# Two-layer vision tower on one Trainium2 core: the attention stage with centred rows, tiles of three sequences and ternary weights by rounding

## What was changed

It does six things.

1. `rms_w` is multiplied into the weights for queries, keys, values and gates: four ScalarE instructions ahead of the first expert. The two gains per half on the activations are gone.
2. The eight head products of the first half take the centred rows, before the norm. VectorE evicts them and multiplies by the root in the same instruction (`s_qkd`); ScalarE copies the spread root to SBUF for it (`root_row`). The rows times the root go to another buffer (`xa`), for tokens and gates. Squares and spreads of both halves stand between the head products; `ln_pair` is gone, and with it 25 of the 27 fillers.
3. Attention goes in six tiles: 108, 108 and 72 tokens in each half. Score and turned buffers move. All second-half heads stand in round 0, and turn(0) behind them.
4. `ternary` adds and takes off a constant that rounds to whole numbers, with a minimum of 1, and a third instruction takes the maximum with -1 and writes float32r. The pass over w1 stands ahead of the first softmax, the pass over w2 behind `softmax_out(0)`.
5. The first expert's `down` waits for its chunks one by one.
6. ScalarE's second-round body moves to the end of its program, and the branch hint is gone.

```diff
-AT = 2 * S
-NAT = T // AT
+AT = 3 * S
+ATILES = ((0, AT), (AT, AT), (2 * AT, NT - 2 * AT), (NT, AT), (NT + AT, AT), (NT + 2 * AT, NT - 2 * AT))
+NAT = len(ATILES)
+GATE_COLUMN = (0, 1, 4, 2, 3, 5)
+WHOLE = 12582912.0
...
-            return (2, 3, 4, 7)[q % 4] if q < 8 else (4, 7)[q % 2]
+            return (2, 3, 4, 7, 0)[q % 5] if q < 8 else (4, 7)[q % 2]
...
             def down(c, x):
                 i = x % 2
                 pe.wait_ge(s_dnw[c][i], 16 * (x // 2 + 1))
-                pe.wait_ge(ps[c]["act"], (x + 1) * KI)
                 if x >= 1:
+                    pe.wait_ge(ps[c]["act"], (x + 1) * KI)
                     pe.wait_ge(ps[c]["yt"], x)
                 for m in range(KH):
                     for k in range(KI):
+                        if x == 0 and m == 0:
+                            pe.wait_ge(ps[c]["act"], k + 1)
...
-            ln_pair(LN_ATT, s_add)
-            pe.wait_ge(s_load["wqkv"], 16)
-            pe.wait_ge(s_load["wga"], 16)
...
-                if q % 8 == 0:
-                    pe.wait_ge(s_aff, affine_count(LN_ATT + n))
-                if q == 2:
-                    pe.wait_ge(s_norm, spreads(LN_ATT + 1))
+                if q == 0:
+                    pe.wait_ge(s_wsc, 2 * KH)
+                    pe.wait_ge(s_cen, LN_ATT + 1)
+                if q == 3:
+                    pe.wait_ge(s_cen, LN_ATT + 2)
+                if 5 <= q < 8:
+                    pe.wait_ge(s_qkd, q - 4)
+                if q == 8:
+                    pe.wait_ge(s_norm, spreads(LN_ATT + 1))
+                    pe.wait_ge(s_ge, 1)
+                if q == 9:
+                    pe.wait_ge(s_vgc, 1)
+                if q >= 10:
+                    pe.wait_ge(s_qkc, q - 9)
...
-            for q in range(8):
+            for n in range(2):
+                pe.wait_ge(s_add, n + 1)
+                ln_mean(LN_ATT + n, h[:, :, half(n)])
+            stay_warm(2, 4)
+            heads(0)
+            ln_square(LN_ATT)
+            heads(1)
+            ln_spread(LN_ATT)
+            heads(2)
+            ln_square(LN_ATT + 1)
+            heads(3)
+            heads(4)
+            ln_spread(LN_ATT + 1)
+            for q in range(5, 8):
                 heads(q)
+            pe.wait_ge(s_abs, 2)
+            pe.matmul(bank[:, 1, 8:10], ones[:], asum[:], start=True, stop=True).then_inc(s_absp, 1)
             gates()
             scores(0)
-            pe.wait_ge(s_abs, 2)
-            pe.matmul(bank[:, 7, 0:2], ones[:], asum[:], start=True, stop=True).then_inc(s_absp, 1)
             scores(1)
             tokens(0)
             for t in range(NAT):
-                if t < 2:
-                    for q in range(8 + 4 * t, 12 + 4 * t):
+                if t == 0:
+                    for q in range(8, 12):
                         heads(q)
...
+                if t == 0:
+                    for q in range(12, 16):
+                        heads(q)
+                    turn(0)
                 if t + 1 < NAT:
                     tokens(t + 1)
-                turn(t)
+                if t >= 1:
+                    turn(t)
...
+            sc_.wait_ge(s_load["wqkv"], 16)
+            sc_.wait_ge(s_load["wga"], 16)
+            for k in range(KH):
+                for w in (wqkv, wga):
+                    sc_.activation(w[:, k, :], w[:, k, :], ACT.Identity, scale=vec[:, V_RMS + k:V_RMS + k + 1],
+                                   bias=0.0).then_inc(s_wsc, 1)
             turned(0, 0)
...
-            ahead = sc_.mark_branch_hint_location()
             experts(0)
-            sc_.br_lt(more, 1, on_true="act_on", on_false="act_more").branch_hint(ahead)
+            fork = nc.cur_bb
+            sc_.br_lt(more, 1, on_true="act_on", on_false="act_more")
...
             absolutes(0)
-            for n in range(2):
-                affine(LN_ATT + n, V_RMS, None)
+            sc_.wait_ge(s_bc, spreads(LN_ATT))
+            sc_.activation(root_row, bank[:, spread_bank(LN_ATT), 0:NT], ACT.Copy).then_inc(s_root, 1)
             absolutes(1)
...
+            keep_gates()
+            exponents(0)
+            keep_tokens(0)
+            exponents(1)
             for t in range(NAT):
-                if t < 2:
-                    for q in range(8 + 4 * t, 12 + 4 * t):
+                if t == 0:
+                    for q in range(8, 16):
                         keep_heads(q)
+                    keep_turned(0)
...
+            def keep_heads(q):
+                c, m = q // 4, q % 4
+                dve.wait_ge(s_qk, q + 1)
+                dve.wait_ge(s_root, 1)
+                dve.scalar_tensor_tensor(out=(qt, kt)[c][:, m, half(0)], in0=bank[:, head_bank(q), 0:NT],
+                                         scalar=DH ** -0.5 if c == 0 else 1.0, in1=root_row, op0=ALU.mult,
+                                         op1=ALU.mult).then_inc(s_qkd, 1)
+
+            for n in range(2):
+                ln_center(LN_ATT + n)
+            ln_eps(LN_ATT)
+            ln_norm(LN_ATT)
+            for q in range(3):
+                keep_heads(q)
+            ln_eps(LN_ATT + 1)
+            for q in range(3, 5):
+                keep_heads(q)
+            ln_norm(LN_ATT + 1)
+            for q in range(5, 8):
+                keep_heads(q)
...
-                dve.tensor_scalar(qtmp[:, 0, :], flat, ws[:, c:c + 1], -0.5, ALU.mult, ALU.is_lt).then_inc(s_v, 1)
-                dve.tensor_scalar(qtmp[:, 1, :], flat, ws[:, c:c + 1], 0.5, ALU.mult, ALU.is_gt).then_inc(s_v, 1)
-                chain[0] += 2
-                dve.wait_ge(s_v, chain[0])
-                link(dve, dve.tensor_tensor(q[:].rearrange("p k n -> p (k n)"), qtmp[:, 1, :], qtmp[:, 0, :], ALU.subtract))
+                tmp = qtmp[:, c, :]
+                link(dve, dve.tensor_scalar(tmp, flat, ws[:, c:c + 1], WHOLE, ALU.mult, ALU.add))
+                link(dve, dve.tensor_scalar(tmp, tmp, WHOLE, 1.0, ALU.subtract, ALU.min))
+                link(dve, dve.tensor_scalar(q[:].rearrange("p k n -> p (k n)"), tmp, -1.0, None, ALU.max))
...
             ternary_scale()
+            ternary(0)
             softmax_in(0)
             for t in range(NAT):
                 if t + 1 < NAT:
                     softmax_in(t + 1)
                 softmax_out(t)
-                if t < 2:
-                    ternary(t)
-                if t == 1:
+                if t == 0:
+                    ternary(1)
                     split_shift()
```

More of the change, by code:

```diff
@@ L187, in stat_bank @@
         def stat_bank(i):
+            if i == LN_ATT:
+                return 1
             if LN_GRU <= i < LN_MOE or i % 2 == 0 or i >= LN_OUT:
@@ L1320, in _ @@
                         affine(LN_MLP + 1, V_L1G, V_L1B)
+            sc_.br("act_done")
+            with nc.body("act_more", parent=fork, valid_engines=[mybir.EngineType.Activation]):
+                sc_.wait_ge(s_lturn, 2)
+                experts(1)
+                sc_.br("act_on")
+            nc.switch_bb("act_done")
         @block.vector
```

158 lines of the change are left out of this document (79 added, 79 removed).

## What the kernel has to compute

```
t = rms_norm(layernorm(h)) * rms_w
gates = sigmoid(t @ w_gates)
q, k, v = t @ wq, t @ wk, t @ wv            # 8 heads of 64
attn = softmax(causal(q k^T / 8))           # within one image: 36 tokens
h = h + ((attn v) * gates) @ wo
...
s = 1 / clip(mean(|w|), 1e-5)               # one number for w1, one for w2
wq = clip(round(w * s), -1, 1) / s
```

## The kernel as it stood

| | |
|---|---|
| median of 3 runs | 410.18 us (407.36 to 410.93) |
| the profiled execution's time | 408.69 us |
| its span, first to last instruction | 406.9 us |
| mean granted TensorE clock | 0.975 of full |
| busy: TensorE, its weight loads | 94%, 80% |
| busy: VectorE, ScalarE, GpSimd | 53%, 37%, 21% |
| chain that ended last | TensorE 69%, VectorE 8%, DMA 8%, ScalarE 4% |
| experts, first product to the last spread | 142 to 291 us of the span |
| attention stage, means to next mean | 291.4 to 358.4 us |

### One profiled run, no edit

How to read it: one execution, slowest core, us unless ns; L and a number is a source line. 1 busy time by engine, 2 the same in 40 slices (tenths; PEclk the granted TensorE clock), 3 DMA queues, 4 the chain that set the end, 5 groups by cost and what they waited for, 6 DMA issues and landing times.

```text
span 406.9 us, 6374 instructions
## 1 busy us (share of the span) xinstructions
PE 380.9 (94%) x2421; PEld 323.7 (80%) x2421; DVE 217.2 (53%) x478; ACT 150.1 (37%) x321; POOL 85.9 (21%) x103
## 2 busy tenths in 40 slices
PE   7999999999999995999989999899999889999983
PEld 5787787788778785998979899899877555678983
DVE  0345688777874423424242432426512998525995
ACT  1035665666512402222121212212164434435980
POOL 2013454544511470112020210202010000000001
PEclk9999999999999799999999999999989999989996
DMA  7999998000000126575748567503700000000002
GB/s 229 356 329 293 299 387 300 3 0 2 1 2 2 30 80 206 176 226 143 264 100 308 140 220 223 144 2 62 225 0 2 0 2 2 3 0 2 0 2 61
DMA packets 32020, 49.12 MB, mean 121 GB/s; under 512 B 2128, under 2 KB 29040, under 8 KB 29936
## 3 DMA queue, kind: packets, MB, share of 16 engines
q1 hardware_dynamic: 29840, 46.05, 34.7%
q0 software_dynamic: 2144, 2.60, 4.1%
HBM read 39.00 MB, written 9.64 MB: 120 GB/s over the span
## 4 chain that ended last, share of the span: by engine, by line
PE 69%; DVE 8%; DMA 8%; issue 5%; ACT 4%; SPq 2%; another core or an unknown queue 1%; POOL 1%; DVEq 0%; POOLq 0%
PE bank L649 14%; PE bank L779 14%; PE bank L796 9%; DMA wg<-slots 7%; PE bank L531 6%; PE bank L545 4%; PE bank L597 2%; PE bank L971 2%; PE bank L909 2%; PE bank L630 2%; PE bank L898 2%; PE bank L567 1%; PE bank L851 1%; PE bank L959 1%
## 5 line engine op out<-in xcount | busy, mean ns | idle before, releaser
L779 PE MATMUL bank<-tt,wup 128*128 128x192 f32 x512 | 87.4, 327 | 4.7 <-DVE gru_x L1527 3.4
L779 PEld LDWEIGHTS bank<-tt,wup 128*128 128x128 f32 x512 | 83.0, 190 | 5.5 <-DVE gru_x L1527 3.7
L1525 DVE TENSOR_TENSOR scratch<-bank,scratch 128x192 f32<-128x192 f32 x64 | 22.7, 355 | 89.4 <-ACT scratch L1191 84.5
L451 POOL TENSOR_TENSOR rm<-ve,half_neg 96x3 f32<-96x3 f32 x24 | 21.3, 888 | 154.8 <-DVE ve L1354 131.6
L649 PE MATMUL bank<-gru_x,wg 128*128 128x288 f32 x192 | 50.8, 408 | 0.0
L1191 ACT ACTIVATE scratch<-bank 128x192 f32<-128x192 f32 x64 | 21.1, 331 | 75.1 <-PE bank L779 66.8
L649 PEld LDWEIGHTS bank<-gru_x,wg 128*128 128x128 f32 x192 | 35.5, 190 | 8.8
L501 POOL DMA_INDIRECT mixed<-wg,token x14 | 19.8, 1417 | 107.3 <-DVE wg L1539 105.2
L470 POOL TENSOR_TENSOR sq<-sq 128x288 f32<-128x288 f32 x14 | 26.0, 1857 | 23.8 <-ACT sq L1107 23.8
L545 PEld LDWEIGHTS bank<-mean_h,sq 128*96 128x96 f32 x204 | 20.9, 167 | 3.5 <-ACT sq L1107 0.8
L796 PE MATMUL bank<-gru_x,wdn 128*128 128x192 f32 x128 | 21.9, 329 | 1.3 <-DVE gru_x L1527 1.3
(11 more groups left out here) (223 smaller groups left out, 652.6 us busy)
## 6 DMA issues: line engine op xcount, KB each, us to landing
wup<-w_up SPq DMA_DIRECT2D x8, 2048.0 KB, 8.8
wdn<-w_down SPq DMA_DIRECT2D x8, 1024.0 KB, 6.2
slots<-empty SPq DMA_DIRECT2D x2, 2385.0 KB, 17.7
wg<-w_gru SPq DMA_DIRECT2D x4, 1024.0 KB, 10.8
wup<-w SPq DMA_DIRECT2D x2, 1024.0 KB, 6.8
wg<-slots SPq DMA_DIRECT2D x16, 99.4 KB
xp<-w_qkv SPq DMA_DIRECT2D x1, 1536.0 KB, 16.4
xp<-patches SPq DMA_DIRECT2D x2, 432.0 KB, 6.3
```

Of the source, the lines that this page charges most:

```text
L451: pool.tensor_tensor(root, ve[i % 2][:], half_neg[0:TT, :], ALU.pow).then_inc(s_pow, 1)
L779: last = pe.matmul(bank[:, 2 + m % 4, g * 256:g * 256 + C], wup[i][:, k, g * I + m * P:g * I + (m + 1) * P], xg[i][:, k, :], start=(k == 0 ...
L1525: dve.tensor_tensor(gt[m % 2], bank[:, 2 + m % 4, 0:C], sg[m % 2], ALU.mult).then_inc(s_vact[c], 1)
```

## Measured

New time over old: 0.974, so faster.

The changed kernel takes 398.06 us as the median of its runs (396.6 to 399.47), beside 408.77 for the kernel before on the same chip: ratio 0.974 (0.970 to 0.979), so 10.7 us less. A second set of runs gave 398.7 beside 410.04: ratio 0.976 (0.971 to 0.982), 11.3 us less. Medians are over all executions of a run; the ratios leave out those in a slower state that some executions show. The forecast was 399, and faster. The profiled execution took 398.72 us, with a span of 397.0 at a mean granted clock of 0.974.

What follows compares the result with a forecast made beforehand. TensorE, busy 94% of the span, was taken as the bound. Savings of 4.4 + 3.75 + 0.5 + 0.8 + 1.5 = 10.95, say 11 us, off 410.2 gave 399.2, stated as 399; range 392.5 to 404.5.

Steps and rivals of the forecast that it cites:

- Head products before the root: Attention normalisation: 5.2 us instead of 9.67 from the means, 4.4 us less; then some 0.6 us waiting for gates.
- Six tiles: Attention loop: two token products of 1.88 us fewer, 3.75 us less, and 0.5 us less for gates.
- The waits behind VectorE's first pass: Attention, first ternary pass ahead of the first softmax: head products 9 and 10 wait 0.86 and 0.88 us.
- The ternary pass: VectorE in attention: 3.7 us a pass instead of 4.75, last instruction 1.2 us, at worst 2.3.
- Gains into the weights: ScalarE ahead of the first expert's copy: 3.3 to 4.1 us under 4.72 us of idle time, no change in time.
- The down product by chunks: First expert: the down product starts when the up product ends, 1.5 us less, bounds 0.3 and 1.6.
- The prediction's slower case by the clock: TensorE, attention's first half at 1.2 GHz: would cost 11.3 us, about 411 to 415 us; chance 3%.
- The rival of the hold-up: First expert: ScalarE's late sigmoid no longer held up, 4.6 us less besides the 11, 394 to 395 us; chance 12%.
- Side-by-side products: Attention scores and values: paired products stop paying at 108 rows, 5.2 us more, 404 us; chance 8%.
- no head start: Attention: products of rows not yet normalised wait after all, tiles alone gain, 405 to 407 us; chance 3%.

Runs made afterwards that it cites:

- the second execution: The changed kernel with no edit, profiled a second time; its attention stage took 56.5 us, with no fall of the clock in it.

## Review

### Why the prediction was right, point by point

**Head products before the root.** Forecast 4.4 us less and a new wait of 0.56 ahead of the gates, so 3.84 net. (The forecast's own terms, 4.8 of work and 0.35 of waiting against 9.67, give 4.5.) Means to gate products took 17.60 us before, 13.76 and 13.75 in the two executions after: 3.84. The single waits were 0.4 at the first spread (1.36 us from the head product at 293.69 to the spread at 295.05, where a head product takes 0.97), none at the second, and 0.53 at the gates. Giving up the order costs 3.0 of it (the run with heads behind both spreads).

**Six tiles.** 3.75 and 0.5 forecast; together with its share of waits 5.3 shown by eight tiles of 72. From the start of one row to the next a full tile took 1.80 (tokens) + 0.74 (turning) + 1.40 (mask and scores) + 0.89 (values) = 4.8 us, forecast 5.0, and values waited 0.22 and 0.61 where 0.33 and 0.78 were forecast.

**The waits behind VectorE's first pass** (0.86 and 0.88, so 1.74, at head products 9 and 10) were taken too high. In the second execution the two head products from 309.56 on last 3.02 us up to the next one's start, where two take 1.98, so 1.04 us are waits, 0.63 of them in the bracket; where the clock was low just ahead there were none. With 0.22 and 0.61 at the values that makes 1.87 behind the gates, where 2.85 was forecast. So at full clock gates to next mean fell from 49.36 to 42.75 us, 6.6; the forecast's terms give 5.6 (3.75 + 0.5 + 4.2 - 2.85), and with the measured waits 6.6.

**The ternary pass.** 1.2 us was taken for its last instruction between 1.2 and 2.3; it took 1.23. The Trainium skill, VectorE: DVE Perf Modes, walkthrough of the pipeline's modes, gives one tensor operand in SBUF two elements a cycle in fp32 and two-operand forms one; the rows agree, 1.23 against 2.29 us for 2048 elements, and they show it for a float32r output too. The shorter pass brought nothing measurable in the stage, with the clock low; at full clock it wasn't tried.

**Gains into the weights.** Forecast 3.3 to 4.1 us under 4.72 of idle time, at least 0.6 left; measured 3.4 (136.69 to 140.09) and 0.50 left. The cover was smaller than read, since ScalarE's copy itself came 1.1 us earlier (141.74 to 140.60), behind the shorter fall of the clock. In the second execution nothing was left:

```profile
140.38 0.28 ACT L1260 ACTIVATE wga<-wga,vec 128x8 f32<-128x8 f32 x1
140.67 0.49 ACT L1213 ACTIVATE tt<-bank 128x384 f32<-128x384 f32 x1
```

The first up product started at 141.30 there, against 141.23, so it cost at most 0.1 us; but the cover that the prediction counted on is used up.

**The down product by chunks.** 1.5 us is what the wait is worth up to the first down product (4.23 against 2.72), as forecast, but only about 0.6 of it reached the attention's means. The prediction let the later experts' waits for rows move along with the down product; they grew instead (4.7 us in sum with the wait for all eight chunks, 5.0 to 5.7 without). That is inside its bounds of 0.3 to 1.6. Beside it stands a fall of the clock that the edit neither brings nor takes away. In all ten profiled executions of the changed kernel and its edits with twelve scatters and no pause, also in the one that waits for all eight chunks, the clock fell to its lower level for 3.4 us, starting between 152 and 158, around the end of TensorE's idle time in the hold-up or just behind it, and the products in that stretch ran slow, which costs up to 1.7 us. From the last eight up products to the next block (the turning of rows) the changed kernel took 5.7 and 5.4 us, the kernel before 5.5, and the run with nine scatters, without the fall, 4.0; the run that waits for all eight, with the fall, 6.9. Before, no fall stood here in the one execution recorded, behind an idle time of 3.44; why is not settled. The prediction's slower case by the clock had its place in the attention stage; a fall was given 1.7 to 3.4 us inside the range, and between the first expert and the end of the stage there were two in the first execution.

**So the sum.** Forecast 10.95. Measured 10.7 and 11.3 by medians, 9.96 by the two spans. That it came out so near is partly luck: the terms of the stage were right at full clock, and what was off elsewhere cancelled. In the profiled pair the stretch from the last eight up products to the attention's means got 0.7 us longer (135.3 to 135.9) where 1.5 less was forecast: 2.2 us, of which the fall of the clock took 1.7 and longer waits for rows 0.5. The fall in the stage took 2.0. Against these stand 1.0 more from waits that stayed away in the stage, 1.1 from the shorter fall ahead of the experts, and 1.2 from a hold-up that was that much shorter (13.6 to 12.4 us from the first to the last eight up products): 10.95 - 4.2 + 3.3 = 10.05, and 0.1 was given back behind the stage. The 1.1 and the 1.2 aren't the change's doing: the fall ahead of the experts was 6.8 us again in two edited kernels, and the last stretch took 12.4 us in five of the ten executions and 13.8 to 14.0 in the other five.

**The rival of the hold-up** did not come true: the hold-up stayed. But it was right in that several us of time lie there: 3.0 to 4.6 us of idle TensorE, which six scatters fewer gave back. The hint has no part in it, and the shift of ScalarE's stream didn't end it; the scatters are what holds. *Side-by-side products* and *no head start* are excluded by the rows above.

### What to carry to other kernels

Work that needs only centred rows can run before a norm's root is known, if an eviction can multiply by the root; the gain is the head start less what one must wait at its other end. Where a tile's product costs by the columns of its weights (1.7 to 1.8 us here at 72 rows and at 108), taller tiles save whole products, and the chain of the smaller engines behind that product is what to recount. A wait that is dissolved early can be given back in later waits (here 1.5 us at the first expert's down product, and about 0.6 left seven experts on), so compare up to the end of the stage, not up to the next block.

### What the runs showed of the hardware

**Scatters hold up other engines' signals.** With twelve scatters sent 1.24 us apart, TensorE's signals that a chunk is done reach ScalarE late: in the changed kernel its sigmoid started at 144.11, 146.80, 152.48, 153.95, where TensorE needs 1.30 us for a chunk. With six it started every 1.3 us, and with twelve in two lots of six, the second sent when the first had landed, also:

```profile
146.85 0.33 ACT L1233 ACTIVATE scratch<-bank 128x192 f32<-128x192 f32 x1 [0.97 <-PE bank L788]
148.15 0.33 ACT L1233 ACTIVATE scratch<-bank 128x192 f32<-128x192 f32 x1 [0.97 <-PE bank L788]
149.45 0.33 ACT L1233 ACTIVATE scratch<-bank 128x192 f32<-128x192 f32 x1 [0.97 <-PE bank L788]
```

What in the chip holds them wasn't tried, and how many scatters may be sent without a pause isn't known closer than between six and nine. The length varied from one execution to the next: 13.9 to 18.1 us from first up to first down product in ten executions of the changed kernel and its edits (18.1 is the one that waits for all eight chunks).

**The clock's falls wander.** The same program had a fall of 6.8 us in its attention stage in one execution and none in another, worth 2.0 us of 58.5. The Trainium skill, TensorE: Matmul & The Clock Gate, part 1, calls the throttled state the default, from which activity releases; the rows agree in so far as the falls came behind idle time (3.0 to 4.6 us in the hold-up) and behind the thin gate products.
